# Expert matmuls of a mixture-of-experts layer in pieces of 256 tokens instead of 512

**Trace summary.** How to read it: one execution, slowest core, us unless ns; L and a number is a source line. 1 busy time by engine, 2 the same in 40 slices (tenths; PEclk the granted TensorE clock), 3 DMA queues, 4 the chain that set the end, 5 groups by cost and what they waited for, 6 DMA issues and landing times.

```text
span 172.3 us, 2478 instructions
## 1 busy us (share of the span) xinstructions
PE 155.7 (90%) x815; PEld 115.7 (67%) x815; DVE 130.5 (76%) x275; ACT 99.7 (58%) x140; POOL 50.1 (29%) x65
## 2 busy tenths in 40 slices
PE   3569899979999998999999999999999999999980
PEld 1159466756874575777788868868868678688860
DVE  5594793999979977688849596795893985958871
ACT  4055483111332658799786867776858677777800
POOL 7847950290822640000061050220500500400000
PEclk9955559999999999999999999999999999999996
DMA  3959100040040000000059833030040000000004
GB/s 98 155 104 252 51 4 0 0 122 4 0 126 0 4 2 0 0 0 0 11 224 464 365 65 98 4 117 5 0 122 0 0 0 0 0 0 2 4 0 122
DMA packets 13397, 10.88 MB, mean 63 GB/s; under 512 B 4629, under 2 KB 12098, under 8 KB 13130
## 3 DMA queue, kind: packets, MB, share of 16 engines
q1 hardware_dynamic: 13386, 10.74, 21.4%
HBM read 10.18 MB, written 0.56 MB: 62 GB/s over the span
## 4 chain that ended last, share of the span: by engine, by line
PE 48%; DVE 30%; issue 8%; ACT 7%; DMA 2%; SPq 1%; POOL 1%; DVEq 1%; ACTq 0%; POOLq 0%
DVE h_lo L896 10%; PE ps L1286 6%; PE ps L1288 5%; PE ps L1287 5%; PE ps L1209 5%; PE ps L1210 5%; PE ps L1211 5%; ACT h_hi L567 3%; PE ps L1082 2%; DVE uc L948 2%; DMA comb_all<-in_x 2%; PE ps L1058 2%; PE ps L1112 2%; PE ps L1051 1%; PE ps L1175 1%
## 5 line engine op out<-in xcount | busy, mean ns | idle before, releaser
L896 DVE TENSOR_TENSOR h_lo<-h_f,h_hi 128x1024 fp32r<-128x1024 f32 x30 | 43.3, 1446 | 13.9 <-ACT h_hi L567 13.9
L563 ACT ACTIVATE h_f<-ps,b_now 128x1024 f32<-128x1024 f32 x30 | 33.6, 1120 | 21.1 <-PE ps L1211 15.8
L389 POOL TENSOR_TENSOR w_lo<-raw,w_hi 128x1024 fp32r<-128x1024 f32 x8 | 20.2, 2522 | 78.6 <-DVE w_hi L726 78.6
L567 ACT ACTIVATE h_hi<-ps,b_now 128x1024 fp32r<-128x1024 f32 x30 | 33.3, 1111 | 0.0
L1286 PE MATMUL ps<-h_hi,w_hi 128*128 128x512 f32 x64 | 26.2, 410 | 1.9 <-DVE h_lo L896 1.9
L1209 PE MATMUL ps<-n_hi,w_hi 128*128 128x512 f32 x64 | 25.4, 397 | 0.0
L1288 PE MATMUL ps<-h_lo,w_hi 128*128 128x512 f32 x64 | 25.3, 396 | 0.0
L1210 PE MATMUL ps<-n_hi,w_lo 128*128 128x512 f32 x64 | 25.2, 394 | 0.0
L1287 PE MATMUL ps<-h_hi,w_lo 128*128 128x512 f32 x64 | 25.1, 393 | 0.0
L1211 PE MATMUL ps<-n_lo,w_hi 128*128 128x512 f32 x64 | 24.9, 389 | 0.0
L1286 PEld LDWEIGHTS ps<-h_hi,w_hi 128*128 128x128 f32 x64 | 12.0, 188 | 7.2 <-DVE h_lo L896 4.5
(11 more groups left out here) (193 smaller groups left out, 240.8 us busy)
## 6 DMA issues: line engine op xcount, KB each, us to landing
raw<-in_L_ffn_w SPq DMA_DIRECT2D x16, 256.0 KB, 3.1
comb_all<-comb_dram SPq DMA_DIRECT2D x1, 3072.0 KB, 11.8
comb_all<-comb_dram SPq DMA_DIRECT2D x1, 1024.0 KB, 4.9
x<-in_x SPq DMA_DIRECT2D x2, 256.0 KB, 5.1
out<-y SPq DMA_DIRECT2D x4, 128.0 KB, 2.4
comb_all<-in_x SPq DMA_DIRECT2D x1, 256.0 KB, 3.9
comb_all<-in_x SPq DMA_DIRECT2D x2, 128.0 KB, 3.8
comb_all<-in_ctx SPq DMA_DIRECT2D x1, 256.0 KB, 4.4
```

The source lines that it names most:

```text
L389: pool.tensor_tensor(w_lo[:, slot, :], raw[:, slot, :], w_hi[:, slot, :].bitcast(F32), ALU.subtract).then_inc(s["p_wlo"], 1)
L563: act.activation(h_f[:, g % 2, :], src, ACT.Silu, bias=bias)
L567: act.activation(h_hi[:, g % 4, :], src, ACT.Silu, bias=bias).then_inc(s["a_hi"], 1)
L896: dve.tensor_tensor(h_lo[:, g % 4, :], h_f[:, g % 2, :], h_hi[:, g % 4, :].bitcast(F32), ALU.subtract).then_inc(s["v_lo"], 1)
```

**Timings so far.**

| | before |
|---|---|
| time, median of 3 runs | 174.01 us |
| span of the profiled execution | 172.3 us |
| TensorE matmul busy | 155.7 us, 815 matmuls |
| TensorE weight load busy | 115.7 us, 815 loads |
| VectorE busy | 130.5 us |
| ScalarE busy | 99.7 us |
| TensorE idle ahead of L1286, waiting for VectorE's h_lo | 1.9 us, 5 waits |
| granted TensorE clock from 60 to 160 us | 1.00 of full speed |

**Task.**

```python
probs = softmax(flat @ router_w)                 # flat: (1024, 128)
topw, topi = top_k(probs, 2)
combine = sum(one_hot(topi, 8) * topw[..., None], axis=1)
h = silu(einsum('td,edf->tef', flat, w1) + b1)   # w1: (8, 128, 512)
y = einsum('tef,efd->ted', h, w2) + b2           # w2: (8, 512, 128)
out = einsum('te,ted->td', combine, y)
```

**Patch.** Each call of `up_half` and `down_half` goes over its 512 tokens in two pieces of 256 columns. For each piece all three products are run, in the order low x high, high x high, high x low. The matmuls of the expert part become 768 instead of 384, with half the columns each; the number of columns, the splitting into halves, the semaphores and the work of the other engines stay.

```diff
             def up_half(hi, lo, bank, half):
 
-                o = ps[:, bank + half, :]
-                cols = slice(512 * half, 512 * half + 512)
-                pe.matmul(o, hi, n2_hi[:, cols], start=True, stop=False)
-                pe.matmul(o, lo, n2_hi[:, cols], start=False, stop=False)
-                return pe.matmul(o, hi, n2_lo[:, cols], start=False, stop=True)
+                for q in range(2):
+                    o = ps[:, bank + half, 256 * q:256 * q + 256]
+                    cols = slice(512 * half + 256 * q, 512 * half + 256 * q + 256)
+                    pe.matmul(o, lo, n2_hi[:, cols], start=True, stop=False)
+                    pe.matmul(o, hi, n2_hi[:, cols], start=False, stop=False)
+                    m = pe.matmul(o, hi, n2_lo[:, cols], start=False, stop=True)
+                return m
...
-                o = ps[:, 6 - 2 * slot + half, :]
-                cols = slice(512 * half, 512 * half + 512)
-                pe.matmul(o, hi, h_hi[:, g % 4, cols], start=(c == 0), stop=False)
-                pe.matmul(o, lo, h_hi[:, g % 4, cols], start=False, stop=False)
-                return pe.matmul(o, hi, h_lo[:, g % 4, cols], start=False, stop=(c == FC - 1))
+                for q in range(2):
+                    o = ps[:, 6 - 2 * slot + half, 256 * q:256 * q + 256]
+                    cols = slice(512 * half + 256 * q, 512 * half + 256 * q + 256)
+                    pe.matmul(o, lo, h_hi[:, g % 4, cols], start=(c == 0 and q == 0), stop=False,
+                              skip_group_check=True)
+                    pe.matmul(o, hi, h_hi[:, g % 4, cols], start=False, stop=False, skip_group_check=True)
+                    m = pe.matmul(o, hi, h_lo[:, g % 4, cols], start=False, stop=(c == FC - 1),
+                                  skip_group_check=True)
+                return m
```

**Effect.** The kernel now needs 0.9% more time.

The kernel became slower by 0.9%: the ratio of its time to that of the kernel before is 1.009, 95% interval 1.0052 to 1.0129. The medians of 18 runs each are 176.65 us and 175.0 us, the lowest runs 175.27 us and 173.95 us. The ratio is taken from the fast runs alone, 16 of the 18 of the changed kernel; the other two took 178.46 and 503.6 us. Single runs of either kernel spread over some 3 us, and profiles with a longer low-clock stretch ahead of the experts start them later (74.56 us in one of the experiments against 71.4); the two profiled executions compared here, with spans of 172.3 us before and 173.6 us after, had the same clock there (0.85 of full speed from 20 to 40 us in both).

The account below looks back on a forecast made before the run. TensorE was taken to bound the expert stage: 174.0 us + 7.7 us more TensorE time for 768 matmuls - 1.4 us filled into stalls = 180.3 us. Predicted 180.0 us, 80% range 176.5 to 184.5; slower by over 0.2%: 0.88.

Parts of the forecast that it names:

- TensorE is the bound: Expert stage: 384 matmuls x 0.232 = 89.1 us of roughly 95 us, with only five waits for h_lo, 1.9 us in all.
- Its 17 starts of 0.232 us: Expert stage before the change: 17 matmul starts from 109.65 to 113.59 us, said to lie 0.232 us apart.
- the weight loads hide: Expert matmuls: a load of 0.110 us just hides under a 0.126 us piece; the recorded 188 ns is no lower bound.
- The feared 0.188 us a piece: Opposite risk in the expert matmuls: rounded-format loads don't overlap as float32 ones do; about 228 us; no separate chance given.
- the size of the fixed part of a matmul: Expert matmuls: 0.019 us independent of columns, so 0.126 us per 256-column piece and 7.7 us more TensorE time.
- The way out to the other side: Expert matmuls: 0.019 us is no fixed cost, 0.113 us a piece, kernel about 172.0 us; faster by over 0.2%: 0.06.
- what comes back from the stalls: TensorE's five waits for VectorE's h_lo hold 2.8 us; slower matmuls fill an estimated half, 1.4 us.
- the order and the repeated chunk don't matter: Expert products: their order and the repeated high chunk change nothing, as every matmul keeps its load (815 for 815).

**Why the forecast was right in its direction and four times too large.**

**The main cause.** TensorE sets the end of the expert part, and a 512-column product cut into two of 256 takes a little longer there: 2 x 0.1196 = 0.239 us against 0.231 in the up projection, 2 x 0.1180 = 0.236 against 0.2335 in the down projection. Over 192 products in each projection that is 2.0 us of TensorE time. Without TensorE's waits for VectorE's low part of the hidden values (taken away in both kernels by cutting GpSimd's subtraction, which had slowed VectorE) the expert part indeed became 1.92 us longer, 90.88 to 92.80 us. In the real kernel it became 1.31 us longer, 94.10 to 95.41, and the whole kernel 0.9% slower (ratio 1.009, 1.0052 to 1.0129). With the up projection alone in pieces an expert took 0.10 us more in the steady state, with the down projection alone 0.007 us more, with both 0.14 us more: most of the loss comes with the up projection, and 0.03 us an expert only when both are cut.

**Right: TensorE is the bound.** The forecast took TensorE as what sets the pace, with few waits. The matmuls took 2.0 us more and the end moved by 1.3. (Its 17 starts of 0.232 us are 17 distances between 18 starts; the number holds.)

**Right: the weight loads hide.** Loads are recorded at 188 to 190 ns, longer than the 119 ns between two pieces, and the forecast said that this record is no lower bound, since eight matmuls of 8 columns with full loads had gone by at 0.110 us each. With pieces cut unequally, both 128 and 192 columns cost 0.111 to 0.112 us, so about 0.111 us is what a load takes in a stream, and a 256-column piece of 0.117 to 0.120 us just covers it. The feared 0.188 us a piece, and 228 us for the kernel, didn't come. The margin is under 0.01 us: cut at 384 + 128 and 320 + 192, the kernel took 187.15 us. In the Trainium skill, page TensorE: Matmul & The Clock Gate, the section "LDWEIGHTS (loading the stationary operand)" puts a load's ns at its columns over 1.2, here 107 ns for 128; by that figure, too, a load is shorter than a piece, and the 0.110 us agree with it to within 4 ns.

**Wrong: the size of the fixed part of a matmul.** The step that failed was this: at 2.4 GHz 512 columns stream in 0.213 us, so 0.019 us of the 0.232 us between starts are a fixed cost, and a piece of 256 columns costs 0.107 + 0.019 = 0.126 us. Much of the 0.019 us grows with the columns. In the up projection 256, 384 and 512 columns cost 0.1196, 0.175 and 0.2309 us, a straight line of 0.435 ns per column (not 1/2.4 = 0.417) with 0.008 us fixed, under half of the 0.018 us that a 512-column matmul takes there beyond 0.213. In the down projection 0.118 and 0.2335 us leave 0.0025 us fixed, and with the down projection alone in pieces nothing (0.1169 against 0.2335). So the term that was put at 768 x 0.126 - 89.1 = 7.7 us measured 2.0 us. The warning was there: one width gives one number and can't be split into a slope and a constant, and the nominal clock is no measured slope. A misread row seemed to bear the 0.126 out: eight 128-column float32 matmuls ahead of the experts at 0.124 us each. That took the 0.99 us from the first one, at 60.23 us, to the start of the next group for the time of the eight. The last of the eight and that next group:

```profile
61.01 0.28 PE L1194 MATMUL ps<-mixw,n_t 128*128 128x128 f32 x1
61.22 0.48 PE L1183 MATMUL ps<-mixb,ones_row 1*128 1x256 f32 x1
```

The eight lie (61.01 - 60.23) / 7 = 0.111 us apart, like those of 8 columns, and 0.20 us follow the last. So these rows, too, show the price of a load and nothing of a fixed cost per matmul. The way out to the other side that the forecast named, 0.113 us a piece and 172.0 us, was too low as well: in no kernel did the 256-column pieces of a projection average under 0.1169 us.

That 512 columns can stream close to the nominal rate is shown in the kernel before, in another format: five of its filler matmuls in bfloat16, ahead of the experts at full clock, each with a weight load of its own.

```profile
67.05 1.24 PE L1035 MATMUL ps<-ident_bf 128*128 128x512 bf16 x5
```

Their starts lie 0.216 us apart, under 0.003 us over the 0.2133 of one column per cycle. The rounded four-byte operands of the experts take 0.231 to 0.234 us for the same columns and clock. So the surplus comes with these operands and not with every matmul; the two streams differ in more than the format (the filler streams one small tile four times over), and no run changed the format alone.

In the Trainium skill, page TensorE: Matmul & The Clock Gate, the section "Back-to-back issue gap" gives the distance between starts of matmuls taken by themselves at full clock as the columns over 2.4 plus 2.5 ns, 216 ns for 512 and 109 ns for 256; for a stream of loads and matmuls in pairs, as here, it puts 512 columns at about 131 ns. The bfloat16 rows, each with a load, agree with the 216. In the experts 231 to 234 and 117 to 120 ns were measured, so neither level is met there, and the measurement decides. But the constant of 2.5 ns would make the cut cost 384 x 2.5 ns = 1.0 us, an estimate that is nearer to the 2.0 us measured than the 7.7 us of the forecast; the 2.5 ns of the down projection in the changed kernel agree with it, the 8 ns of the up projection don't.

**Overestimated: what comes back from the stalls.** The forecast let 1.4 us of the longer matmuls vanish into five waits for VectorE. The five cost 3.25 us before (0.58 us beyond the usual distance and 0.11 at the restart, the last one 0.17 us less) and 2.67 us after: 0.6 us came back, and 0.1 to 0.2 us more in small gaps elsewhere. That share of the added time, 0.7 of 2.0 us, is larger than the share forecast, 1.4 of 7.7; what was too large is the amount. The stalls shrank and never closed, because VectorE's chain in them starts from the end of the down projection ahead, which moved back with the rest. The chain of the changed kernel at one of them (start us, length us, what):

```profile
110.18 0.13 PE ps L1292
...
111.19 1.27 DVE uc L948
112.46 2.38 DVE h_lo L896
114.84 0.04 issue
114.89 0.39 PE ps L1289
```

From the end of that down projection (110.31 us) to TensorE's restart it takes 4.58 us; in the kernel before it is the same, from 109.82 to 114.39 us, 4.57 us. Only the 36 pieces that TensorE streams meanwhile (18 matmuls before) got longer, and those alone fill the wait.

**Right: the order and the repeated chunk don't matter.** With the pieces kept and the old order of the three products the expert part took 95.37 us against 95.41, and behind each of the three products the distance is the same to 0.2 ns, though the repeated high chunk comes at another place. A chunk that stands in TensorE already is loaded again: 1,199 loads for 1,199 matmuls.

**What stays open.** The price of cutting depends on the operand that streams. With the down projection streaming the tokens instead of the hidden values, its pieces went from 0.1180 to 0.1199 us; with the other weights in the up projection, or fewer accumulation starts, nothing changed. It also depends on what is around it: with the up projection uncut the same down pieces cost 0.1169 us. Whether it is where the streamed tile lies in memory, which engines touch it meanwhile, or its values was not tried.

**What to carry to other kernels.**

To price a cut of matmuls, take the distance between starts at two widths of the same format in the same kind of stream and draw the line; subtracting columns over the nominal clock from one width puts the whole surplus into the constant. When reading a group of rows, divide by the distances inside the group and not by the time to whatever comes next. Weight loads that hide under the stream cost nothing here, and they set a floor (0.110 to 0.112 us for 128x128 four-byte chunks): pieces above it cost little, pieces below it waste the rest. If TensorE's waits for another engine begin at TensorE's own results, longer matmuls fill only part of them.

**What the runs showed of the hardware that was not expected.**

The experts' surplus over one column per cycle is there at full clock only. In the profile of the kernel with the up projection alone in pieces, the clock was low as the experts began, after TensorE had been busy for 0.78 of the microsecond from 70 us and for all of the two before it; TensorE's timeline there, and then one stretch of one microsecond (us, busy us and instructions of each engine, granted clock, DMA share, GB/s):

```profile
72.10 0.42 PE L1212 MATMUL ps<-n_lo,w_hi 128*128 128x256 f32 x1
...
72.95 0.41 PE L1210 MATMUL ps<-n_hi,w_lo 128*128 128x256 f32 x1
```

```profile
72.00:73.00 1.00, 1.00 (x7) 1.00 (x6) 0.97 (x4) 0.59 (x2) 0.00 (x0) 0.50 0.00 0
```

The granted clock of 0.50 is the 1.2 GHz level. Four pieces in 0.85 us are 0.2125 us each, and at 1.2 GHz 256 columns are 0.2133 us: no surplus at all. The level 2.4 GHz gives 0.107 us and 0.117 to 0.120 us were measured. The Trainium skill, page TensorE: Matmul & The Clock Gate, section "Back-to-back issue gap", says the same of the low level: columns over 1.2, with no constant. The trace agrees (0.2125 against 0.2133 us). So the 10% beyond the nominal rate is no cost counted in TensorE's cycles, and which resource sets it no run here shows. In that profile the low clock took some 1.5 us (16 pieces, 0.093 us each) more than at full clock, as much as the whole effect under study, which is why steady stretches were compared.

The other finding is that the rate depends on what streams: at 512 columns the tokens are the cheaper ones (0.2309 us in the up projection against 0.2335 for the hidden values in the down projection), at 256 columns the dearer ones (0.1196 against 0.1180). Only at 256 columns was the operand changed by itself.
